# Slot stage: biases of the experts loaded once and added by TensorE, query projections moved into the expert groups; expert head reworked

**Profile.** The page is one execution under the profiler, slowest core; times in us unless marked ns, Lnnn a source line. Parts: engine busy times, 40 slices in busy tenths (PEclk is TensorE's granted clock), DMA queues, the critical chain, the costliest instruction groups (busy, mean ns, idle before and its releaser), DMA issues. The chain is left out here.

```text
span 1902.5 us, 24967 instructions
## 1 busy us (share of the span) xinstructions
PE 1544.1 (81%) x8006; PEld 1170.1 (62%) x8006; DVE 1175.2 (62%) x2127; ACT 818.7 (43%) x1353; POOL 700.7 (37%) x578
## 2 busy tenths in 40 slices
PE   5999999995578797696786786575999863999997
PEld 3767676774256575675765552154777543888886
DVE  4788788776389998999996631045445423343433
ACT  4444344440569869679783131012322121232322
POOL 6353435343055755656775200000001122333332
PEclk9999999998779899899899797788999985999999
DMA  5433343331100000000000809912930028664221
GB/s 192 169 121 137 142 148 154 128 123 47 36 1 1 2 1 1 1 1 1 2 1 1 322 1 373 377 54 60 297 91 15 14 81 336 210 222 133 37 38 25
DMA packets 59030, 194.77 MB, mean 102 GB/s; under 512 B 9536, under 2 KB 36544, under 8 KB 41696
## 3 DMA queue, kind: packets, MB, share of 16 engines
q1 hardware_dynamic: 49120, 176.69, 25.4%
q0 software_dynamic: 9792, 16.60, 4.2%
HBM read 128.09 MB, written 65.18 MB: 102 GB/s over the span
## 5 line engine op out<-in xcount | busy, mean ns | idle before, releaser
L936 DVE TENSOR_TENSOR_SCAN s_hs<-s_dA,bank 128x512 f32<-128x512 f32 x256 | 301.4, 1204 | 13.2 <-ACT s_dA L795 8.6
L652 PE MATMUL bank<-ident,s_w 128*128 128x128 f32 x1024 | 173.2, 297 | 46.6 <-DVE s_hs L936 35.4
L663 PE MATMUL bank<-ident,s_hs 128*128 128x128 f32 x1024 | 171.6, 295 | 48.3 <-DVE s_hs L936 27.4
L1047 POOL TENSOR_TENSOR s_w<-s_dtxT,s_bc 128x512 f32<-128x512 f32 x128 | 133.1, 1042 | 154.2 <-PE bank L652 149.4
L663 PEld LDWEIGHTS bank<-ident,s_hs 128*128 128x128 f32 x1024 | 130.2, 152 | 81.1 <-DVE s_hs L936 46.8
L795 ACT ACTIVATE s_dA<-s_dt,s_neg_a 128x512 f32<-128x512 f32 x256 | 172.9, 713 | 8.9 <-DVE s_hs L936 8.9
L39 PE MATMUL bank<-s_w,s_xT 128*128 x702 | 172.1, 390 | 2.6 <-DVE s_hh L2338 1.3
L652 PEld LDWEIGHTS bank<-ident,s_w 128*128 128x128 f32 x1024 | 128.4, 152 | 68.3 <-DVE s_hs L936 41.5
L39 PE MATMUL bank<-xT,w_in_high 128*128 128x512 f32 x512 | 165.3, 398 | 2.9 <-DVE xT L343 2.0
L1056 POOL TENSOR_TENSOR s_y<-s_y,s_part 128x512 f32<-128x512 f32 x120 | 154.4, 1288 | 29.7 <-ACT s_part L807 29.3
L408 DVE SCALAR_TENSOR_TENSOR acc<-bank,taps,acc 128x511 f32<-128x511 f32 (+2 forms) x192 | 143.2, 746 | 25.9 <-ACT acc L297 21.3
(11 more groups left out here) (352 smaller groups left out, 2965.0 us busy)
## 6 DMA issues: line engine op xcount, KB each, us to landing
s_w<-expert_parts SPq DMA_DIRECT2D x16, 2176.0 KB, 12.3
s_W<-in_s_W SPq DMA_DIRECT2D x32, 1024.0 KB, 19.7
expert_rows<-s_pad SPq DMA_DIRECT2D x8, 2193.0 KB, 21.9
expert_low<-in_s_w SPq DMA_DIRECT2D x16, 1088.0 KB, 5.0
expert_parts<-expert_high SPq DMA_DIRECT2D x16, 1088.0 KB, 4.0
expert_parts<-expert_low SPq DMA_DIRECT2D x16, 1088.0 KB, 4.0
s_Wg<-in_s_Wg SPq DMA_DIRECT2D x16, 1024.0 KB, 20.8
w_in<-in_W_inT SPq DMA_DIRECT2D x4, 1024.0 KB, 7.1
```

Of the source, the lines that this page charges most:

```text
L652: mm = pe.transpose(input_bank(g, c)[:, t * P:(t + 1) * P], w[:, g % 2, t, c * P:(c + 1) * P], ident[:, :])
L663: mm = pe.transpose(state_bank(g, t)[:, c * P:(c + 1) * P], hs[:, g % 2, c, t * P:(t + 1) * P], ident[:, :])
L936: dve.tensor_tensor_scan(hs[:, g % 2, c, :], dA[:, (g * MI + c) % AHEAD, :], input_bank(g, c)[:, :], 0.0, ALU.mult, ALU.add).then_inc(hs_r ...
L1047: pool.tensor_tensor(w[:, g % 2, t, :], dtxT[:, b % 2, t, :], bc[:, b % 2, t, g % S:g % S + 1].broadcast_to([P, INNER]), ALU.mult).then_in ...
```

**Starting point.**

| | before |
|---|---|
| time, median of 3 (range) | 1907.85 us (1906.18 to 1908.68) |
| profiled execution: its own time / span | 1904.4 us / 1902.5 us |
| PE, DVE, ACT, POOL busy | 1544.1, 1175.2, 818.7, 700.7 us |
| mean granted TensorE clock | 0.916 |
| slot stage, 1036 to 1137 us (up to the join): PE busy, clock, GB/s | 79.8 us, 0.85, 152 |
| slot stage, 1137 to 1243 us (expert groups) | 61.3 us, 0.79, 358 |
| slot stage, 1243 to 1310 us (last group's tail, cross attention) | 49.8 us, 0.86, 5 |
| expert stage, 1562 to 1570 and 1570 to 1580 us: granted clock | 0.50, 0.50 |
| expert stage, 1580 to 1600 us: PE busy, clock | 0 us, 0.50 |

**Task.**

```python
q = broadcast(slot_query, (B, 16, 256))
o = q + mha(q, x, x, d_*)                      # 16 slots read the tokens, 16 heads
h = layernorm(o, e_ln_g[slot], e_ln_b[slot])   # one expert for each slot
u = silu(h @ e_W1[slot] + e_b1[slot])          # 256 -> 1024
g = silu(h @ e_Wg[slot] + e_bg[slot])
o = o + (u * g) @ e_W2[slot] + e_b2[slot]      # 1024 -> 256
out = mha(x, o, o, c_*)                        # the tokens read the slots
```

```python
scores = softmax(layernorm(x) @ Wg.T); w, idx = top_k(scores, 2)
h = silu(xt @ W1[e].T) * (xt @ W3[e].T);  out += w_e * (h @ W2[e].T)
```

**Change tried.** In the slot stage the biases of all 16 experts are loaded once, as 16 rows. A one-hot matrix `of_expert` times these rows starts each PSUM bank of a group, and the products with the weights accumulate on it, so the bias loads of the groups, the VectorE additions and their waits are gone. ScalarE takes silu from PSUM bank by bank, VectorE multiplies in two halves. The query projections of batch 0 and 1 run around the join, those of batch 2 and 3 after the second product of expert groups 0 and 1. `score(0)` stands ahead of `turn(1)`, and `keep_busy(n)`, n matmuls whose result nobody reads, stands at the head of the slot stage (12), after `turn(1)` (20), and four times in the expert stage (12, 4, 16, 80). The output copies of batches 0 to 2 move into the convolution stage; its GpSimd no longer waits for the scattered rows, SyncE waits for them ahead of the first expert load instead; in its last iteration the ranks and slots of batch 2 are computed after the second of four blocks.

```diff
@@ slot stage, SyncE
-            def load_bias(q):
-                for g in range(G):
-                    sp.dma_start(e_bias[GW * g:GW * g + B, :], a["s3_bias"][q * G + g:q * G + g + 1, :].broadcast_to([B, 2 * F])).then_inc(bias_loaded, 16)
-            sp.wait_ge(bias_zero, 1)
-            load_bias(0)
+            sp.dma_start(e_bias[:, :], a["s3_bias"][:, :]).then_inc(bias_loaded, 16)
             for q in range(NQ):
                 ... (loads of W1 and Wg as before)
-                if q:
-                    sp.wait_ge(pre_ready, 4 * q)
-                    load_bias(q)
@@ slot stage, TensorE
+            def keep_busy(n):
+                for _ in range(n):
+                    pe.matmul(bank[7][:, 0:P], ident[:, :], ident[:, :], start=True, stop=True)
+            keep_busy(12)
             turn(0)
...
+            pe.wait_ge(setup_dve, 3)
+            score(0)
             turn(1)
-            pe.wait_ge(setup_dve, 4)
-            score(0)
+            keep_busy(20)
             pe.wait_ge(loaded, 16 * 9)
             for b in range(B):
-                if b == B - 1:
-                    query(0)
                 turn_probs(b)
                 if b + 1 < B:
                     score(b + 1)
                 else:
-                    query(1)
+                    query(0, (0,))
                 mix_inputs(b)
                 if b + 2 < B:
                     turn(b + 2)
-                elif b == B - 1:
-                    query(2)
                 value(b)
-            query(3)
+            query(0, (1,))
+            pe.wait_ge(pr_exp, 2 * B)
+            query(1, (0,))
...
             mm.then_inc(jpe, 1)
+            query(1, (1,))
             pe.wait_ge(join, KD + 7)
...
-            pe.wait_ge(q_ready, KD * B)
+            pe.wait_ge(bias_loaded, 16)
+            pe.wait_ge(of_expert_ready, 1)
             for q in range(NQ):
-                pe.wait_ge(hx_ready, q + 1)
+                need(pe, q_ready, KD * min(q + 2, B))
                 for j, (w, there) in enumerate(((W1, W1_loaded), (Wg, Wg_loaded))):
+                    for c in range(2):
+                        need(pe, silu_ready, q * 4 + (2 * j + c + 1) - 4)
+                        pe.matmul(bank[2 * j + c][:, :], of_expert[:, q, :], e_bias[:, j * F + c * 512:j * F + (c + 1) * 512], start=True, stop=False)
+                    if j == 0:
+                        pe.wait_ge(hx_ready, q + 1)
                     pe.wait_ge(there, (q + 1) * (16 * G))
...
                 mm.then_inc(y_psum, 1)
+                if q + 2 < B:
+                    query(q + 2, (0, 1))
@@ slot stage, ScalarE
-                act.wait_ge(pre_ready, q * 4 + 4)
-                act.activation(pre[:, :], pre[:, :], ACT.Silu).then_inc(silu_ready, 1)
+                for c in range(4):
+                    act.wait_ge(u_psum, q * 4 + c + 1)
+                    need(act, ug_ready, q * 2)
+                    act.activation(pre[:, c * 512:(c + 1) * 512], bank[c][:, :], ACT.Silu).then_inc(silu_ready, 1)
@@ slot stage, VectorE
-                dve.wait_ge(bias_loaded, (q + 1) * (16 * G))
-                need(dve, ug_ready, q)
-                for c in range(4):
-                    dve.wait_ge(u_psum, q * 4 + c + 1)
-                    dve.tensor_tensor(pre[:, c * 512:(c + 1) * 512], bank[c][:, :], e_bias[:, c * 512:(c + 1) * 512], ALU.add).then_inc(pre_ready, 1)
-                dve.wait_ge(silu_ready, q + 1)
-                need(dve, ugT_psum, q)
-                dve.tensor_tensor(ug[:, :], pre[:, 0:F], pre[:, F:2 * F], ALU.mult).then_inc(ug_ready, 1)
+                need(dve, ugT_psum, q * 2)
+                for c in range(2):
+                    dve.wait_ge(silu_ready, q * 4 + c + 3)
+                    half = slice(c * 512, (c + 1) * 512)
+                    dve.tensor_tensor(ug[:, half], pre[:, half], pre[:, F + c * 512:F + (c + 1) * 512], ALU.mult).then_inc(ug_ready, 1)
@@ convolution stage
+            for b in range(B - 1):
+                at(sp, h_ready, 2 * b + 2)
+                sp.dma_start(out[b * T:(b + 1) * T, :].rearrange("(t p) d -> p t d", p=P), h[:, b, :, :]).then_inc(route.out_started, 16)
+            sp.dma_start(out[B * T:B * T + P, :], h[:, B, 0, :]).then_inc(route.out_started, 16)
...
-                if b:
-                    route.pe_ranks(pe, b - 1)
+                    if b and m == (MI - 1 if more else 1):
+                        route.pe_ranks(pe, b - 1)
...
             route.pool_scatter(pool, B - 2)
-            pool.wait_ge(route.scattered, 16 * 2 * TT * (B - 1))
@@ expert stage
-            for b in range(B):
-                sp.dma_start(out[b * T:(b + 1) * T, :].rearrange("(t p) d -> p t d", p=P), h[:, b, :, :]).then_inc(out_started, 16)
-            sp.dma_start(out[TOK:TOK + P, :], h[:, B, 0, :]).then_inc(out_started, 16)
+            sp.dma_start(out[TOK - T:TOK, :].rearrange("(t p) d -> p t d", p=P), h[:, B - 1, :, :]).then_inc(route.out_started, 16)
+            sp.wait_ge(route.scattered, 16 * 2 * TT * (B - 1))
...
+            keep_busy(12)
             route.pe_turn(pe, B - 1)
+            keep_busy(4)
             route.pe_logits(pe, B - 1)
+            keep_busy(16)
             route.pe_ranks(pe, B - 1)
...
+            keep_busy(80)
             pe.wait_ge(table_ready, 3)
             turn(0)
             turn(1)
```

More of the change, by code:

```diff
@@ L1118, in slot_stage @@
         cols, mask, slotT = sb("cols", [P, KD, 7]), sb("mask", [P, KD, H]), sb("slotT", [P, KD, NS])
-        e_bias, e_b2 = sb("e_bias", [P, 2 * F]), sb("e_b2", [P, KD, NS])
+        e_bias, of_expert, e_b2 = sb("e_bias", [NS, 2 * F]), sb("of_expert", [NS, NQ, P]), sb("e_b2", [P, KD, NS])
         rows, c_bo = sb("rows", [R, 4, D]), sb("c_bo", [P, D])
@@ L1148, in slot_stage @@
             sem(n) for n in ("first_loaded", "loaded", "bias_loaded", "W1_loaded", "Wg_loaded", "W2_loaded"))
-        bias_zero, setup_pe, setup_dve, qblk_ready = sem("bias_zero"), sem("setup_pe"), sem("setup_dve"), sem("qblk_ready")
+        hx_zero, of_expert_ready, setup_pe, setup_dve, qblk_ready = sem("hx_zero"), sem("of_expert_ready"), sem("setup_pe"), sem("setup_dve"), sem("qblk_ready")
         stats, var, veps, rstd_ready, xn_ready, xT_psum, xT_ready = (sem(n) for n in ("stats", "var", "veps", "rstd_ready", "xn_ready", "xT_psum", "xT_ready"))
@@ L1156, in slot_stage @@
         join, jpool, jpe, jact = sem("join"), sem("jpool"), sem("jpe"), sem("jact")
-        hx_ready, u_psum, pre_ready, silu_ready, ug_ready, ugT_psum, ugT_ready, y_psum, yx_ready, yT_psum, o2_ready = (
-            sem(n) for n in ("hx_ready", "u_psum", "pre_ready", "silu_ready", "ug_ready", "ugT_psum", "ugT_ready", "y_psum", "yx_ready", "yT_psum", "o2_ready"))
+        hx_ready, u_psum, silu_ready, ug_ready, ugT_psum, ugT_ready, y_psum, yx_ready, yT_psum, o2_ready = (
+            sem(n) for n in ("hx_ready", "u_psum", "silu_ready", "ug_ready", "ugT_psum", "ugT_ready", "y_psum", "yx_ready", "yT_psum", "o2_ready"))
         kv_psum, kv_ready, kblk_ready, vblk_ready, vw_psum, vw_ready = (sem(n) for n in ("kv_psum", "kv_ready", "kblk_ready", "vblk_ready", "vw_psum", "vw_ready"))
@@ L1237, in value, with query @@
                 mm.then_inc(v_psum, 1)
[L1239 to L1246, removed]
+            def query(b, ms):
+                for m in ms:
                     for k in range(KD):
-                        mm = pe.matmul(bank[2 * (b % 2) + m][:, :], wts["cWq"][:, k, m * P:(m + 1) * P], xT[:, b, k, :], start=(k == 0), stop=(k == KD - 1))
-                mm.then_inc(q_psum, 1)
+                        mm = pe.matmul(bank[2 * min(b, 1) + m][:, :], wts["cWq"][:, k, m * P:(m + 1) * P], xT[:, b, k, :], start=(k == 0), stop=(k == KD - 1))
+                if ms[-1] == KD - 1:
+                    mm.then_inc(q_psum, 1)
+            keep_busy(12)
             turn(0)
@@ L1260, in _ @@
                     mm = pe.matmul(bank[3][:, m * HS:(m + 1) * HS], wts["dWkT"][:, k, m * P:(m + 1) * P], qblk[:, k, :], start=(k == 0), stop=(k == KD - 1))
+            mm.then_inc(setup_pe, 1)
             for g in range(2):
@@ L1296, in _ @@
             mm.then_inc(jpe, 1)
-            pe.wait_ge(q_ready, KD * B)
+            pe.wait_ge(bias_loaded, 16)
+            pe.wait_ge(of_expert_ready, 1)
             for q in range(NQ):
-                pe.wait_ge(hx_ready, q + 1)
+                need(pe, q_ready, KD * min(q + 2, B))
                 for j, (w, there) in enumerate(((W1, W1_loaded), (Wg, Wg_loaded))):
+                    for c in range(2):
[3 more added lines that the diff above has]
+                        pe.wait_ge(hx_ready, q + 1)
                     pe.wait_ge(there, (q + 1) * (16 * G))
                     for c in range(2):
-                        need(pe, pre_ready, q * 4 + (2 * j + c + 1) - 4)
                         for k in range(KD):
@@ L1307, in _ @@
                                 mm = pe.matmul(bank[2 * j + c][GW * g:GW * (g + 1), :], hx[:, k, g, :], w[:, g, k, c * 512:(c + 1) * 512],
```

(70 more changed lines are left out.)

**Estimate beforehand.** The prediction named two bounding places, among them the slot stage's wait for weights. Its terms, 8 + 4 + 7 + 1 + 5 + 4 = 29 us, were cut to 27 for overlap, giving 1881 us, range 1873 to 1893 us.

**Outcome.** Run time went down by 1.7%.

| | before | after |
|---|---|---|
| median of 4 runs (range) | 1907.26 us (1906.18 to 1908.68) | 1876.59 us (1873.35 to 1879.86) |
| ratio, 95% interval | | 0.9829 (0.9807 to 0.985) |
| profiled execution: its own time / span | 1904.4 / 1902.5 us | 1876.65 / 1874.8 us |
| PE, DVE, ACT, POOL busy | 1544.1, 1175.2, 818.7, 700.7 us | 1584.8, 1162.7, 819.8, 699.7 us |
| mean granted TensorE clock | 0.916 | 0.931 |

The account below looks back on a forecast made before the run.

Parts of the forecast that it names:

- Dips in the stream: Slot stage's expert groups: bias loads slow the weights' stream in three stretches; loading the biases early gains about 8 us.
- Additions and silu of the last group: End of the slot stage's groups: pipelined by bank, they finish before the last W2 lands, worth about 4 us.
- Queries: Slot stage ahead of the last value product: moving most query projections away gains 7 us of 9.
- Head of the slot stage: Clock-keeping matmuls and the earlier score at the slot stage's start: between 0 and 3 us, counted as 1.
- TensorE has no gap ahead of the groups: Slot stage before the expert groups: TensorE works without a gap there; no size of its own.
- Bias products "fit into idle time": Slot stage's expert groups: added bias matmuls and moved queries fit into TensorE's idle time; no cost counted.
- Barrier: Expert stage's start: VectorE waited 7.8 us, mostly for the scattered rows; about 5 us go.
- Expert head: Start of the expert stage: with the clock up, the logits and first up product give back some 4 us.
- the forecast's way to slower: Clock-keeping matmuls outlast their gaps and queries break the weights' stream, ending near 1915 us; chance of slower 0.04.
- the gather keeps its length: Expert head: the gather between the logits and the first up product takes as long as before.

**Why the prediction was right in size, and where its steps missed.**

The forecast was 1881 us in a range of 1873 to 1893, and the kernel took 1876.6 us. The main cause of the gain is the slot stage: 23.6 of the 27.7 us between the two profiled spans lie there, above all because the bias loads no longer slow the weights (9.6 us) and because most query projections no longer stand ahead of the join (7.4 us). The largest single piece, 11.4 us, is the weights' stream, from the issue of the second group's W1 load to the last product with W2: 104.9 us before, 93.4 us after.

**Dips in the stream, forecast at 8 us: right cause, too small.** Three rounds of bias loads stood between the weights. In the kernel before, VectorE's last additions show when the last round landed, right behind the dip from 1232 to 1236 us:

```profile
1237.32 2.48 DVE L1570 TENSOR_TENSOR s_xn<-bank,s_e_bias 128x512 f32<-128x512 f32 x4 [17.40 <-DMA s_e_bias<-in_s_bias]
```

With the loads alone taken out of the kernel before, the stretch shrank by 9.6 us; with them alone put into the changed kernel, unread, it grew by 12.2 us and the kernel took 1890.1 us. The forecast counted only the stretches in which the rate fell to 137, 219 and 221 GB/s (6.5 us by these three rates over 4 us each, against 422 GB/s; the rest of its 8 us lies in the stretches beside them). It left out the stream's end, where the kernel before moved 92 GB/s from 1242 to 1247 us while a share of 0.22 of the engines was busy:

```profile
1242.00:1247.00 5.00, 1.29 (x8) 0.89 (x8) 1.00 (x1) 1.08 (x2) 0.00 (x0) 0.68 0.22 92
```

Put into the changed kernel, the loads brought such an end back: 160 and 98 GB/s in the stretches of 2 us from 1232 to 1236. Each of these loads copies one row to 4 partitions. The Trainium skill, in "DMA: Bandwidth & Descriptors", "Rules for kernel authors", says that a leading broadcast of c copies confines the whole DMA to at most c of the 16 engines. The row above fits that as far as it goes: its mean share of 0.22 is near 4 of 16 engines, though a mean does not say which engines work. In the dips themselves the share stays near 1.0 at a third to a half of the rate; what holds the engines there is not shown.

**Additions and silu of the last group, forecast at 4 us: the step failed for the kernel before.** Its W2 product waited for the W2 load, not for this chain:

```profile
1244.39 1.08 ACT L1438 ACTIVATE s_prT<-bank 128x512 f32<-128x512 f32 x2 [2.64 <-PE bank L1312]
1247.09 5.39 PE L1318 MATMUL bank<-s_W,s_prT 128*32 128x256 f32 x64 [2.74 <-DMA s_W<-in_s_W]
```

The chain was done 1.6 us before the weights. Only when the bias loads were gone did it become the wait; the change's stretch is 1.9 us shorter than with the bias loads alone gone, and this is put down to the chain. The prediction added it to the dips as if both stood end to end.

**Queries, forecast at 7 us: right.** With the projections put back ahead of the join the first product with W1 came 7.4 us later, and the stretch of the weights kept its 93.4 us.

**Head of the slot stage, forecast at 1 us: too small.** The first transposes of the probabilities came 4.9 us earlier. Without any clock-keeping matmul they came 23.9 us after the stage's start, against 23.7 with them and 28.6 before. So it is the order of the work, the score ahead of the second transpose, that gave this. The forecast said that TensorE has no gap ahead of the groups, but at this place it had waited 4.3 us for the first probabilities:

```profile
1075.98 1.41 PE L1220 MATMUL bank<-ident,s_pr 128*128 128x128 f32 x8 [4.27 <-DVE s_pr L1499]
```

The clock-keeping matmuls gave another 1.6 us up to the join, of which 0.5 us were left at the first W1 product.

**Bias products "fit into idle time": wrong for the first group.** From the end of the last transpose ahead of the groups to the first W1 product it was 0.75 us before and 3.4 us after, as four matmul records of bias stand there; the first W1 product gained 2.5 us less than the join did. In the later groups they cost nothing: the stream did not break.

**Barrier, forecast at 5 us, most of it for the scattered rows: near in size, the reason only half of it.** The stretch across it, from the convolution stage's last layer-norm statistics to the expert stage's first ones, lost 6.3 us. With the wait alone put back into the changed kernel it grew by only 1.7 us. The kernel before shows what the forecast left out, GpSimd's issue of the scatters, which ran on past VectorE's last addition:

```profile
1553.70 0.69 DVE L2109 TENSOR_TENSOR h<-bank,h 128x512 f32<-128x512 f32 x1 [2.76 <-PE bank L1971]
1556.45 0.96 POOL L1828 DMA_INDIRECT expert_rows<-s_rows,s_slots  x1 [0.30 <-issue]
1562.18 1.41 DVE L1749 BATCH_NORM_STATS2 s_st<-h 128x6 f32<-128x256 f32 x4 [7.79 <-PEq L2419]
```

Of the 7.8 us, 3.0 passed until the last issue was over (1554.4 to 1557.4). Taking 1.1 us for the barrier itself, which is the wait left with the change, an estimate for the rows' landing is the remaining 3.7 us. With the ranks of batch 2 computed two blocks earlier the scatters, whose issue takes ten microseconds, are all out (1528.3) before VectorE's last addition (1530.2), and most of the landing hides behind it as well. So the two edits share the gain: the wait is worth 1.7 us once the ranks are early, and by the estimate 3.7 us while they are late. No run has the early ranks alone against the kernel before, or the wait alone taken out of it.

**Expert head, forecast at 4 us gained: wrong, it lost 2.5 us.** The clock did what was forecast, in part: the logits took 1.95 us instead of 3.60 and the first up product 5.41 instead of 6.44, together 2.7 us and not 4. The first scatter went out 2.2 us earlier. The 16 clock-keeping matmuls ahead of the ranks took back 1.0 us of that: they lasted 5.3 us, where the gap that they fill was 4.3 us before (1573.6 to 1577.9). That is the one place where the forecast's way to slower came true; the 80 took 18.1 us and were over well before the gathered rows came. The clock was not kept to the end: TensorE stood idle for 8 us ahead of the first gathered tile. The step that failed is "the gather keeps its length": it took 6.91 us instead of 2.78 (6.46 in the profile without the clock-keeping matmuls), and the last scatter 8.08 instead of 7.49. With the later expert loads held back until the gather was done, the gather took 2.74 us and the kernel 1871.1 us, a ratio of 0.98 to the kernel before. That ratio's interval, 0.9772 to 0.9827, overlaps the change's, so it is the transfer's time that shows it. What differs is which is issued first, the gather or the next load. The next load's issue, before and with the change:

```profile
1599.63 0.88 SPq L2188 DMA_DIRECT2D s_w<-expert_parts  x2
```

```profile
1565.13 0.88 SPq L2197 DMA_DIRECT2D s_w<-expert_parts  x2
```

Before, the gather (1597.54) went out 2.1 us ahead of the load and took 2.78 us; with the change (1565.71) it went out 0.6 us behind it and took 6.91. Without the clock-keeping matmuls it was 1.3 us behind and took 6.46. That it came first in the kernel before was luck of phase. What sets the scatter's landing, from 4.7 to 8.1 us in four profiles, stays open.

The granted clock shows why the matmuls shortened. First the changed kernel without the clock-keeping matmuls, then with them, between the ranks and the gather:

```profile
1550.00:1574.00 24.00, 1.45 (x6) 1.35 (x6) 10.55 (x58) 0.00 (x0) 12.60 (x13) 0.50 0.87 333
```

```profile
1548.00:1565.00 17.00, 16.70 (x150) 16.51 (x148) 8.18 (x41) 0.00 (x0) 7.69 (x8) 1.00 0.84 325
1565.00:1573.00 8.00, 0.24 (x2) 0.28 (x2) 0.00 (x0) 0.00 (x0) 4.83 (x5) 0.74 0.85 320
```

The Trainium skill, in "TensorE: Matmul & The Clock Gate", "What's actually happening", has the same two levels, 1.2 and 2.4 GHz, set by how busy the array has been; the rows agree, at 0.50 and 1.00. What the clock-keeping matmuls are worth in all stays open: without them the kernel took 1881.6 us, a ratio of 0.9862 (0.9834 to 0.9889) that overlaps the change's 0.9829 (0.9807 to 0.985), while by the profiles they gave 0.5 us up to the first W1 product and the expert stage's head was 1.7 us shorter without them.

The total came out near since the misses cancel, and that is luck: 11.7 us instead of 8 ahead of the groups, 11.4 instead of 12 in them, 6.3 instead of 5 at the barrier, and 2.5 us lost instead of 4 won after it. That is 26.9 us against 29, of which the forecast had kept 27.

**What to carry to other kernels.**

Where a stream of large loads is the bound, look for stretches in which the DMA share is full and the rate is not: a round of four 8 KB rows, each to 4 partitions (128 KB written), cost 3 to 4 us here. Do not add a compute chain to the sum unless the row of its consumer names that chain as the last wait; for a change made of several parts, one run per part is what tells the reasons apart. Before counting on a gather's length, see whether the next bulk load is issued in front of it. Matmuls that only keep the clock must be fewer than the gap holds: here 16 of them cost 1.0 us.

**What the runs showed of the hardware that was not expected.**

A round of small loads to few partitions slows the whole stream and not only its own bytes: 128 KB took what 1.3 MB of weights would take (9.6 us for three rounds, 3.2 us each, at 422 GB/s), while the DMA share stayed at 0.97 to 1.12 in the dips' stretches of 4 us. An indirect gather of 128 rows took 2.7 to 2.8 us when it was issued ahead of the next load and 6.5 to 6.9 us when it was issued 0.6 to 1.3 us behind a 4.4 MB load. And code that two kernels share ran at different lengths: from the first keys of the cross attention to its last addition it is 62.1 us in the profile of the change and 65.5 us in that of the kernel with held loads. The granted clock of the stretch was 0.86 and 0.82, and its matmuls of 128x256 on `s_Wg` took 463 and 544 ns. So a single profile's total does not settle 3 us, and the starts of instructions inside a stage were used for that.
